# Filler products on TensorE inside the score and similarity streams of a cluster layer

### What does this kernel compute?

```python
value, feature, xh = conv1x1(x, Wv, bv), conv1x1(x, Wf, bf), conv1x1(x, W1, b1)
...
centers = conv1x1(centers, Wc, bc).reshape(b, M, c)
sim0 = softmax(centers @ swapaxes(value, -2, -1), axis=-2)        # the score product
centers = (sim0 @ feature).reshape(b, c, CW, CH)
...
cn = cn / maximum(norm(cn), EPS);  xn = xn / maximum(norm(xn), EPS)
sim = sigmoid(sim_beta + sim_alpha * einsum('bmc,bnc->bmn', cn, xn))   # the similarity product
mask = (arange(M) == argmax(sim, axis=1));  sim = sim * mask
out = (einsum('bnc,bmn->bmc', feature, sim) + centers_feature) / (mask.sum(-1) + 1.0)
out = einsum('bmc,bmn->bnc', out, sim)
...
out = conv1x1(out, W2, b2)
```

### What does the change do?

Five fillers are put between the product that spreads the centres and the wait for `valn`; one filler ahead of every fourth group of the score product (4 in all); one ahead of each of the seven blocks of four products of the similarity (7 in all). Two `take` calls (the wait until a PSUM bank is free) move ahead, since the fillers write into banks of later products. Nothing is taken away.

```diff
+STREAM_FILL = 1
+PRODUCT_WAIT, VALUE_WAIT = 1, 5
...
                 last.then_inc(filled("centre_rows"), 1)
 
+                take(pe, ("vt", 0))
+                stay_warm(nc, s, ps(("vt", 0)), VALUE_WAIT)
                 pe.wait_ge(valn_loaded, 16)
                 for g2 in range(GH):
-                    take(pe, ("vt", g2))
+                    if g2:
+                        take(pe, ("vt", g2))
...
                 take(pe, "score")
+                take(pe, "square")
                 for g in range(G):
+                    if g % 4 == 0:
+                        stay_warm(nc, s, ps("square"), STREAM_FILL)
                     if g % 2 == 0:
                         moved(pe, ("vt", g // 2))
...
                 pe.wait_ge(xsq_summed, 3)
-                take(pe, "square")
...
+                take(pe, ("simt", 0))
                 for j in range(J):
+                    stay_warm(nc, s, ps(("simt", 0)), STREAM_FILL)
                     for q in range(4):
...
                 last.then_inc(filled("dot"), 1)
-                take(pe, ("simt", 0))
                 stay_warm(nc, s, ps(("simt", 0)), MASK_WAIT)
```

More of the change, by code:

```diff
@@ L97 @@
 SPREAD_WAIT, TURN_WAIT = 25, 14
-PRODUCT_WAIT = 1
+STREAM_FILL = 1
+PRODUCT_WAIT, VALUE_WAIT = 1, 5
 class Banks:
```

### What does the profiler show before the change?

One profiled execution on the slowest core, in us unless ns is written; L12 is line 12 of the kernel. 1 busy time (PEld: TensorE's weight loads), 2 busy tenths in 40 slices (PEclk: granted clock), 3 DMA queues, 4 the chain that ended last, 5 costly groups with the idle time before them and its releaser, 6 DMA issues. The chain is left out here.

```text
span 538.4 us, 7415 instructions; the slowest of 8 cores (527.9 to 538.4 us)
## 1 busy us (share of the span) xinstructions
PE 464.8 (86%) x2813; PEld 357.9 (66%) x2813; DVE 288.3 (54%) x600; ACT 159.1 (30%) x320; POOL 52.6 (10%) x41
## 2 busy tenths in 40 slices
PE   2799989999999876597999997999799917889983
PEld 1398868767989544245968765866599915768651
DVE  3699899746955341642223219443133300898697
ACT  4510212210202120233410206134022300597395
POOL 6200440000000000051400000200000000021011
PEclk9999999999999988697575999799989966999998
DMA  8800001721264542126940150043766131000002
GB/s 226 286 2 1 0 1 43 191 58 55 61 173 121 145 118 76 51 89 196 293 196 0 51 129 2 14 174 153 195 135 146 42 92 41 1 2 1 1 14 78
DMA packets 33479, 49.19 MB, mean 91 GB/s; under 512 B 6164, under 2 KB 29124, under 8 KB 32516
## 3 DMA queue, kind: packets, MB, share of 16 engines
q1 hardware_dynamic: 28596, 45.92, 30.4%
q10 hardware_dynamic: 4848, 2.80, 1.8%
HBM read 30.39 MB, written 18.32 MB: 90 GB/s over the span
## 5 line engine op out<-in xcount | busy, mean ns | idle before, releaser
L512 PE MATMUL psum<-stream_high,wconv_high 128*98 128x392 f32 (+1 forms) x248 | 80.1, 323 | 0.8 <-DVE stream_low L736 0.8
L512 PE MATMUL psum<-stream_high,wconv_low 128*98 128x392 f32 (+1 forms) x248 | 79.3, 320 | 0.0
L512 PE MATMUL psum<-stream_low,wconv_high 128*98 128x392 f32 (+1 forms) x248 | 79.3, 320 | 0.0
L160 PE MATMUL psum<-small_consts 128*128 128x320 f32 x162 | 55.0, 493 | 24.5 <-PEq L2116 14.1
L160 PEld LDWEIGHTS psum<-small_consts 128*128 128x128 f32 x162 | 33.7, 216 | 39.5 <-issue 20.4
L553 PE MATMUL psum<-band,vt 112*32 112x336 f32 (+6 forms) x312 | 40.6, 642 | 7.5 <-DMA band<-image 7.5
L512 PEld LDWEIGHTS psum<-stream_high,wconv_high 128*98 128x98 f32 x248 | 40.8, 165 | 7.0 <-DVE stream_low L736 2.2
L512 PEld LDWEIGHTS psum<-stream_high,wconv_low 128*98 128x98 f32 x248 | 40.9, 165 | 3.9
L512 PEld LDWEIGHTS psum<-stream_low,wconv_high 128*98 128x98 f32 x248 | 40.9, 165 | 3.8
L553 PEld LDWEIGHTS psum<-band,vt 112*32 112x32 f32 x312 | 22.5, 132 | 24.5 <-issue 20.7
L1751 POOL CAST hq<-act 128x448 fp8e5<-128x448 f16 x14 | 10.1, 722 | 181.6 <-DVE act L1957 150.9
(11 more groups left out here) (265 smaller groups left out, 832.7 us busy)
## 6 DMA issues: line engine op xcount, KB each, us to landing
band<-image SPq DMA_DIRECT2D x30, 224.0 KB, 4.3
image<-prob SPq DMA_DIRECT2D x12, 392.0 KB, 4.3
turn<-rowf SPq DMA_DIRECT2D x6, 768.0 KB, 3.3
colin<-turn SPq DMA_DIRECT2D x12, 336.0 KB
m<-m_in SPq DMA_DIRECT2D x1, 3584.0 KB, 20.3
band<-image SPq DMA_DIRECT2D x12, 176.0 KB, 4.1
ma<-ma_in SPq DMA_DIRECT2D x1, 1856.0 KB, 24.7
band<-taps_in SPq DMA_DIRECT2D x1, 1372.0 KB, 13.6
```

Of the source, the lines that this page charges most:

```text
L160: nc.tensor.matmul(out[:, 0:WARM_COLS], s.k["ident"][:, :], s.small_consts[:, 0:WARM_COLS], start=True, stop=True)
L512: last = nc.tensor.matmul(ps(key)[0:2 * TAPS, 0:2 * pairs * QV], wconv[w][:, first:first + 2 * TAPS], rows if pairs == QC else rows[:, :, ...
```

### How fast was the old version?

| | us |
|---|---|
| median of 3 runs | 540.98 |
| lowest, highest | 540.7, 566.73 |
| profiled execution | 540.17 |
| its span, slowest core (7) | 538.4 |
| spans of cores 0 to 7 | 529.8, 534.2, 527.9, 533.9, 535.7, 533.8, 528.6, 538.4 |

### What was expected?

It took core 7 as bound by a chain of short stages with TensorE's streams on it; transposes -1.6, score -1.6, similarity +3.8, mask -0.9 gave about -0.3 us (core 4 about +1.5). Predicted 541.5 us, range 537.5 to 546.5.

### Faster or slower?

New time over old: 1.0105, so slower.

The changed kernel takes 547.16 us (median of 4 runs, 544.37 to 547.86); the kernel before took 540.87 in the same comparison. The ratio is 1.0105, 95% interval 1.0079 to 1.0131: slower by 1.05%, about 5.7 us, with an interval of 4.3 to 7.1 us. One execution of the kernel before fell into a slower state of the chip (566.73 us), and the ratios and the means of core spans in this document leave such executions out, so they are not quite the ratios of the medians. The profiled execution took 547.79 us, its slowest core (now core 0) 546.0.

The account below looks back on a forecast made before the run.

Parts of the forecast that it names:

- the clock does next to nothing for the similarity products: Similarity stream: 204 ns a record at full clock, 207 ns averaged mostly at half; strided weight loads set the pace.
- the similarity's fillers and what they give back: Similarity stream and mask: seven fillers add 3.8 us at full clock; nine fillers of the mask wait return about 0.9.
- The sum: Whole stage on core 7: -1.6 - 1.6 + 3.8 - 0.9, about -0.3 us; on core 4 about +1.5 us.
- the score: Score stream: if fillers hold the clock, 5.6 us plus 2.2 us of fillers against 9.44, 1.6 us saved.
- the wait for the values: Value wait, core 7: five fillers (2.7 us) fit into 3.36 us; transposes save 1.6. Core 4: overrun about 1.5 us.
- The one or two us that products behind the score might have given back: Products behind the score, run at full clock, may give back one or two us.
- the prediction's own alternative, a clock that falls: Score and similarity: if sparse fillers don't hold the clock, 0.87 us each, eleven near 10 us, less 1.6 us.

### Why was the prediction wrong: the price of the fillers was too low, and the clock's gain too high?

**The main cause.** The change makes the kernel 1.05% slower, and it is mainly the seven fillers inside the similarity stream that do it. With only these the kernel was slower by a factor of 1.0118 (1.007 to 1.0166), and the mean span of the cores 5.0 us longer; with all of the change but these the factor was 1.0018 (0.9996 to 1.0041), the mean span 0.8 longer. The parts add up: -1.0 for the fillers ahead of the wait for the values, +1.7 for the score's, +5.0 for the similarity's, +5.8 measured for all (540.5 us, set against the 534.7 of the other comparison; each part is uncertain by about 1 us). The stream went from 11.56 to 15.66 us, mean of the cores, and the filler in front of it cost 0.6 more. TensorE is on the chain there and has no other work, so a filler is not hidden: it costs 0.4 us where the clock is full and 1.0 us where it is half.

**Right: the clock does next to nothing for the similarity products.** The prediction said that the weight load of strided positions sets their pace. The load took 297 ns at full and at half clock. With 112 neighbouring columns as weights in place of every seventh (other positions, the same amount of work) it took 178 ns at full clock, and the stream 5.72 us instead of 11.57 on the six cores that held it. The Trainium skill, "SBUF — State Buffer", section "Door 1: The DMA port swizzle", says that reads pay when each goes to a new 16-byte line. Every seventh float32 is 28 bytes from the last, so this trace agrees in direction at full clock (297 against 178 ns), but not at half, where the strided load took 297 ns and the other 307; which step inside the load is slow no run shows. By the Trainium skill, "TensorE: Matmul & The Clock Gate", section "LDWEIGHTS (loading the stationary operand)", 112 columns are an estimate of 112 / 1.2 = 93 ns; the score stream shows 94 ns for each record at full clock (1.51 us for 16 records, the start of a block to the start of the filler behind it), but 179 at half (2.87 us for 16), and the strided stream 204 at full and 207 over the whole stream, most of it at half.

**Wrong in size: the similarity's fillers and what they give back.** The sum had seven fillers at full clock, 3.8 us, less 0.9 at the mask: 2.9 net. Measured, as the mean of the cores, was 4.7 less 0.4: 4.3. The step that failed is that the sum took the clock as held by these sparse fillers: it priced every filler at full clock, and kept the half-clock price for an alternative only. Where the clock held (two of eight cores in the changed kernel, three of eight with these fillers alone) the cost was small, 13.99 us for the stream and 0.6 for the first filler, 3.0 in all. Where it fell, one block with its filler took 2.67 us instead of 1.65, so a filler cost 1.0, and the stream came to 15.8 to 16.5 us. At the mask 1.0 us came back on core 7, for which the 0.9 were forecast. On average it was less, since VectorE's chain ends at 6.5 us whether TensorE is ready or not: cores with a full clock were through with their fillers early and idled for 1.57 us.

**Wrong in sign, and the largest miss: the score.** Forecast was 5.6 us of products and 2.2 of fillers, 1.6 saved. Sixteen records and a filler took 2.13 us at full clock, four times that is 8.5, and the score before cost 8.90 with the wait behind it: at most 0.4 could be gained on average, because a filler costs 0.62 from start to start and not 0.55, and a record 94 ns and not the 88 of a window that cuts records at its edges. And the clock fell on all eight cores before the stream was over, in the second to fourth block; from there a block with filler took 4.1 us. The mean over the cores was +1.7 us (+3.5 on core 7) where -1.6 was forecast, a miss of 3.3 us, more than the 1.4 us of the similarity and the mask (4.3 for 2.9) and the 0.9 us of the wait for the values (-0.7 for -1.6). The one or two us that products behind the score might have given back did not come: square sums and centres took 0.1 us more. On core 7, for which the sum said -0.3, the stage grew by 3.6 us (52.18 to 55.78), and on core 4, for which it said +1.5, by 7.2 (47.30 to 54.46).

The four fillers of the score alone made the kernel slower by a factor of 1.0043 (1.0011 to 1.0075).

**Right in direction: the wait for the values.** The transposes gained more than the 1.6 us forecast (5.63 to 3.23 on core 7), and on cores with a short wait the five fillers overran it. The mean over the cores is -0.7 us, and alone this part made no difference in the time (0.9991, 0.9974 to 1.0009). Where its full clock lasted through most of the score as well (7.02 us on one core), 1.97 us went into the wait for GpSimd's sums.

**Wrong: the range.** It was drawn for the held clock, and ended at 546.5 us, 5.5 above the kernel before, although the prediction's own alternative, a clock that falls, came to some 8 us. The measured case lies between: the clock held for a part of each stream. With the shares read afterwards from the traces the two prices give 4 to 5 us for the similarity and some 2 for the score. Of the kernel before the trace shows only that without fillers the clock fell 2.2 to 5.1 us into either stream.

**Open.** After the mask the wait for the values' return through DRAM was 0.9 us longer in the changed kernel's profile (22.3 us from mask to the last products, 21.4 before), mostly on cores where the transfer came in later than TensorE's fixed fillers were through; it varied in other runs too (21.6 to 22.9), and no run isolated it.

### What carries over to other kernels?

A filler inside a stream that lies on the chain cost 0.4 to 0.6 us here at full clock and 1.0 to 1.2 at half. It can pay only if the real products between two fillers lose more than that at half clock. So first read from two windows, one at each clock, whether the stream's own record time depends on it: here 94 against 179 ns in the score, but 204 against 207 in the similarity, where fillers could buy next to nothing. That is needed but not enough. A block of the score loses 1.4 us at half clock, more than a filler costs, and its fillers still lost time: the clock was full for the first 2.2 to 5.0 us without them, and fell in spite of them. Fillers in a wait hide only where the wait is longer than they are: five of them take 2.8 us, and the waits here were 0.5 to 3.4 us, so together with the faster transposes they came out even. For a stream bound by a strided weight load, look at the stride before the clock.

### What did the runs show of the hardware that was not expected?

- A float32 weight load of 112 columns took 178 ns (full clock) and 307 ns (half) when its columns were neighbours, but 297 ns at both clocks when it read every seventh: the stride costs 119 ns a load at full clock and nothing at half.
- The same 28 products of 64 columns kept the full clock on six of eight cores when they came every 102 ns (5.72 us for 56 records) and lost it on all when they came every 207 ns. The shorter stream alone does not explain that, since the slow one lost the clock 2.3 to 5.1 us after its start. Nor does the pace alone: the score's products of at most 16 columns came every 94 ns and the clock fell under them on all eight cores. The fast case is one run, and no run shows which property of a stream decides.
- One placement of fillers held the clock on some cores and not on others of the same execution: seven in the similarity stream, with no others added, gave 13.99 us on three cores and 15.3 to 16.5 on five.
